# Two stages of a decoder with their groups skewed: four gated experts, weighed ahead of the down product, and local attention

### What does this kernel compute?

```python
        B, S, D = x.shape
        xf = x.reshape(-1, D)
        probs = jax.nn.softmax(xf @ gate, axis=-1)
        w, idx = jax.lax.top_k(probs, TOP_K)
        w = w / jnp.sum(w, axis=-1, keepdims=True)
        oh = jax.nn.one_hot(idx, N_EXPERTS, dtype=xf.dtype)
        comb = jnp.einsum('nk,nke->ne', w, oh)
        out = jnp.zeros_like(xf)
        for e in range(N_EXPERTS):
            h = jax.nn.silu(xf @ w1[e]) * (xf @ w3[e])
            out = out + comb[:, e:e + 1] * (h @ w2[e])
        return out.reshape(B, S, D)
    x = x + _attention(_rmsnorm(x, g1), wq, wk, wv, wo)
```

```python
    B, T, H = inputs.shape
    K = KERNEL_SIZE
    pl, pr = _pad_amounts(K)
    x_pad = jnp.pad(inputs, ((0, 0), (pl, pr), (0, 0)))
    idx = jnp.arange(T)[:, None] + jnp.arange(K)[None, :]
    proj = x_pad @ w2
    local_proj = proj[:, idx]
    q = inputs @ w1
    score = jnp.squeeze(jnp.tanh(local_proj + q[:, :, None, :]) @ v, -1)
    weight = jax.nn.softmax(score, axis=-1)
    local = x_pad[:, idx]
    output = jnp.einsum('btk,btkh->bth', weight, local)
    return output
```

### Which lines change?

In the experts stage the groups are written out and skewed: the norm, the transposition, the router and the twelve slots of one group are placed among the slots of another. The router's weights are split into three BF16 parts, transposed, and spread over the 128 partitions by one BF16 product for each expert. VectorE multiplies each slot's inner values with the spread weights, and the down product has its operands swapped: the weights are the stationary side, the 400 columns of the slot are moved, and all twelve slots add up in one bank. Its result is copied by ScalarE, transposed by TensorE and added to X; GpSimd adds Z to X ahead of that. ScalarE makes the normalised rows and the columns that VectorE made before.

```diff
+    E = EXPERTS1
+    w2 = w[p + "w2"].reshape(E, HIDDEN1, 128, C).transpose(2, 0, 1, 3)
+    expert_of = np.zeros((3, E, E, 128), np.float32)
+    for e in range(E):
+        expert_of[:, e, e, :] = 1.0
     return [("g2", w[p + "g2"][:, None]), ("gate", w[p + "gate"]), ("w1", w[p + "w1"].transpose(1, 0, 2)),
-            ("w3", w[p + "w3"].transpose(1, 0, 2)), ("w2", w2)]
+            ("w3", w[p + "w3"].transpose(1, 0, 2)), ("w2", w2), ("expert_of", expert_of.reshape(3 * E, E * 128))]
...
+    KEEP, SLOTS, PARTS = 2, E * J, 3 * E
...
+            def split(g):
+                if g >= 1:
+                    dve.wait_ge(choice_turned.sem, choice_turned.at(g - 1))
+                src = chosen_w
+                for k in range(3):
+                    dve.drain()
+                    nc.vector.tensor_copy(half16[k][:, :, :], src[:, :, :])
+                    dve.drain()
+                    last = nc.vector.tensor_copy(parts[:, :, k * E:(k + 1) * E], half16[k][:, :, :])
+                    if k < 2:
+                        dve.drain()
+                        nc.vector.tensor_tensor(rest[:, :, :], src[:, :, :], parts[:, :, k * E:(k + 1) * E], ALU.subtract)
+                        src = rest
+                last.then_inc(chosen.sem, 1)
+
+            def weigh(g, k):
+                dve.wait_ge(silu_ready.sem, silu_ready.at(g, k))
+                dve.wait_ge(up_made.sem, up_made.at(g, k))
+                nc.vector.tensor_tensor(product[k % 2][:, :], silu[k % 2][:, :], up_ps[k % 2][:, 0:TOK], ALU.mult).then_inc(up_read.sem, 1)
+                dve.drain()
+                dve.wait_ge(spread_made.sem, spread_made.at(g, k // J))
+                if g >= 1 or k >= 2:
+                    dve.wait_ge(y_made.sem, y_made.at(g, k - 2))
+                nc.vector.tensor_tensor(h[k % 2][:, :], product[k % 2][:, :], spread_ps[:, 0:TOK], ALU.mult).then_inc(h_ready.sem, 1)
...
-
-                for e in range(E):
-                    for j in range(J):
-                        k = e * J + j
-                        dve.wait_ge(silu_ready.sem, silu_ready.at(g, k))
-                        dve.wait_ge(up_made.sem, up_made.at(g, k))
-                        if e >= 2 and j == 0:
-                            dve.wait_ge(y_made.sem, y_made.at(g, e - 2))
-                        nc.vector.tensor_tensor(h[e % 2][:, j, :], silu[k % 2][:, :], bank[4 + k % 2][:, 0:TOK], ALU.mult).then_inc(h_ready.sem, 1)
-                    if e >= 1:
-                        weigh(e - 1)
-                weigh(E - 1)
-                dve.drain()
-                nc.vector.tensor_tensor(acc[:, :, :], acc[:, :, :], group(Z, g), ALU.add)
-                dve.drain()
-                nc.vector.tensor_tensor(group(X, g), group(X, g), acc[:, :, :], ALU.add)
+            nc.vector.tensor_copy(expert_of[:, :], w("expert_of")).then_inc(tables_ready.sem, 1)
+            for k in range(4):
+                route(0, k)
+            statistics(1)
+            for g in range(GROUPS):
+                for k in range(SLOTS):
+                    weigh(g, k)
+                    if g >= 1 and k == 2:
+                        add_output(g - 1)
+                    if g + 1 < GROUPS and 6 <= k < 10:
+                        route(g + 1, k - 6)
+                    if g + 2 < GROUPS and k == 10:
+                        statistics(g + 2)
+            add_output(GROUPS - 1)
...
+            def ahead(g, k):
+                if k >= SLOTS:
+                    g, k = g + 1, k - SLOTS
+                if g < GROUPS:
+                    e, j = divmod(k, J)
+                    if g >= 1 or k >= 2:
+                        pe.wait_ge(silu_ready.sem, silu_ready.at(g, k - 2))
+                    nc.tensor.matmul(gate_ps[k % 2][:, 0:TOK], w1[:, e, j * 128:(j + 1) * 128], cols[g % 2][:, :], start=True, stop=True).then_inc(gate_made.sem, 1)
+                    if g >= 1 or k >= 2:
+                        pe.wait_ge(up_read.sem, up_read.at(g, k - 2))
+                    nc.tensor.matmul(up_ps[k % 2][:, 0:TOK], w3[:, e, j * 128:(j + 1) * 128], cols[g % 2][:, :], start=True, stop=True).then_inc(up_made.sem, 1)
+
+            def spread(g, e):
+                if e == 0:
+                    pe.wait_ge(choice_ready.sem, choice_ready.at(g))
+                if g >= 1 or e >= 1:
+                    pe.wait_ge(h_ready.sem, h_ready.at(g, e * J - 1))
+                nc.tensor.matmul(spread_ps[:, 0:TOK], expert_of[:, e * 128:(e + 1) * 128], choice16[g % 2][:, :], start=True, stop=True).then_inc(spread_made.sem, 1)
+
+            def down(g, k):
+                if g >= 1 and k == 0:
+                    pe.wait_ge(yT_ready.sem, yT_ready.at(g - 1))
+                pe.wait_ge(h_ready.sem, h_ready.at(g, k))
+                nc.tensor.matmul(acc_ps[:, 0:TOK], w2[:, k, :], h[k % 2][:, :], start=(k == 0), stop=(k == SLOTS - 1)).then_inc(y_made.sem, 1)
...
+            turn_x(0)
+            make_logits(0)
+            turn_choice(0)
+            ahead(0, 0)
+            ahead(0, 1)
+            spread(0, 0)
+            for g in range(GROUPS):
+                for k in range(SLOTS):
+                    ahead(g, k + 2)
+                    if k % J == J - 1 and k + 1 < SLOTS:
+                        spread(g, (k + 1) // J)
+                    elif k == SLOTS - 1 and g + 1 < GROUPS:
+                        spread(g + 1, 0)
+                    down(g, k)
+                    if g >= 1 and k == 1:
+                        turn_y(g - 1)
+                    if g + 1 < GROUPS:
+                        if k == 3:
+                            turn_x(g + 1)
+                        elif k == 5:
+                            make_logits(g + 1)
+                        elif k == 9:
+                            turn_choice(g + 1)
...
+            def gate(g, k):
+                act.wait_ge(gate_made.sem, gate_made.at(g, k))
+                if g >= 1 or k >= 2:
+                    act.wait_ge(up_read.sem, up_read.at(g, k - 2))
+                nc.scalar.activation(silu[k % 2][:, :], gate_ps[k % 2][:, 0:TOK], ACT.Silu).then_inc(silu_ready.sem, 1)
+
+            def copy_y(g):
+                act.wait_ge(y_made.sem, y_made.at(g, SLOTS - 1))
+                if g >= 1:
+                    act.wait_ge(y_turned.sem, y_turned.at(g - 1))
+                nc.scalar.copy(yT[:, :], acc_ps[:, 0:TOK]).then_inc(yT_ready.sem, 1)
+
+            normalise(0)
+            copy_cols(0)
+            exponentials(0)
+            normalise(1)
+            copy_choice(0)
+            for g in range(GROUPS):
+                for k in range(SLOTS):
+                    gate(g, k)
+                    if g >= 1 and k == 0:
+                        copy_y(g - 1)
+                    if g + 1 < GROUPS:
+                        if k == 4:
+                            copy_cols(g + 1)
+                        elif k == 7:
+                            exponentials(g + 1)
+                        elif k == 10:
+                            copy_choice(g + 1)
+                    if g + 2 < GROUPS and k == 11:
+                        normalise(g + 2)
+            copy_y(GROUPS - 1)
```

```diff
 def pack_local(w):
-    return [("w1", w["L3_attn_w1"]), ("w2", w["L3_attn_w2"]), ("v_among_zeros", np.pad(w["L3_attn_v"], ((0, 0), (TAPS - 1, TAPS - 1))))]
+    return [("w1", w["L3_attn_w1"]), ("w2", w["L3_attn_w2"]), ("v_among_zeros", np.pad(w["L3_attn_v"], ((0, 0), (127, 127))))]
...
+            for g in range(GROUPS + 1):
+                more = g < GROUPS
+                if more:
+                    tap_sums(g, 0)
+                if g >= 2:
+                    add_output(g - 2)
+                if more:
+                    tap_sums(g, 1)
+                if g >= 1:
+                    shift(g - 1)
+                if more:
+                    tap_sums(g, 2)
+                if g >= 1:
+                    divide(g - 1)
+                if more:
+                    tap_sums(g, 3)
+                if g + 2 < GROUPS:
+                    statistics(g + 2)
+            add_output(GROUPS - 1)
 
...
+            def score_taps(g, r):
+                if r == 0 and g >= 2:
+                    pe.wait_ge(score_copied.sem, score_copied.at(g - 2))
+                pe.wait_ge(tanh_done.sem, tanh_done.at(g, r))
+                for i in range(TAP_RUNS):
+
+                    k = r * TAP_RUNS + i
+                    last = nc.tensor.matmul(tap_ps[g % 2][:, 0:TOK], w("v_among_zeros")[:, 127 - k:255 - k], th[r][:, i, :, :].rearrange("p u t -> p (u t)"),
+                                            start=(k == 0), stop=(k == TAPS - 1))
+                last.then_inc(scored.sem, 1)
...
+                    last = nc.tensor.matmul(out_ps[0:T, u * C:(u + 1) * C], bandT[:, u, :], rows[g % 3][:, u, :], start=True, stop=True)
                 last.then_inc(out_made.sem, 1)
+
+            turn_x(0)
+            project(0)
+            for g in range(GROUPS + 1):
+                more, ahead = g < GROUPS, g + 1 < GROUPS
+                if more:
```

(163 more changed lines are left out.)

222 lines of the change are left out of this document (145 added, 77 removed).

### What does the profiler show before the change?

One profiled execution on the slowest core, in us unless ns is written; L12 is line 12 of the kernel. 1 busy time (PEld: TensorE's weight loads), 2 busy tenths in 40 slices (PEclk: granted clock), 3 DMA queues, 4 the chain that ended last, 5 costly groups with the idle time before them and its releaser, 6 DMA issues. The chain is left out here.

```text
span 4940.2 us, 73186 instructions
## 1 busy us (share of the span) xinstructions
PE 4042.8 (82%) x24668; PEld 2139.5 (43%) x24668; DVE 2780.6 (56%) x6724; ACT 1812.2 (37%) x2762; POOL 1097.8 (22%) x1034
## 2 busy tenths in 40 slices
PE   5777799999986659999967877885568699999984
PEld 2344344444445434444434555443134344444442
DVE  5655666566545546666635444335346566666646
ACT  2254344444432215555533210233144244444433
POOL 5845212212200121111023100000036322222111
PEclk8888799999997759999988886886679699999996
DMA  1000000000000110000000000220000000000000
GB/s 40 1 6 1 23 7 9 6 6 9 3 24 0 12 22 11 11 11 8 8 20 1 3 2 0 45 48 22 5 8 1 21 10 6 6 9 6 6 8 7
DMA packets 112812, 56.30 MB, mean 11 GB/s; under 512 B 102686, under 2 KB 108126, under 8 KB 111582
## 3 DMA queue, kind: packets, MB, share of 16 engines
q1 hardware_dynamic: 112606, 53.59, 4.6%
HBM read 51.06 MB, written 1.98 MB: 11 GB/s over the span
## 5 line engine op out<-in xcount | busy, mean ns | idle before, releaser
L1910 DVE TENSOR_REDUCE L_cross_score_max_parts<-L_cross_scores 128x1 f32<-128x512 f32 (+1 forms) x1344 | 814.6, 652 | 534.2 <-PE L_cross_scores L2056 525.8
L2169 ACT ACTIVATE L_cross_expsT<-L_cross_scoresT 128x800 f32<-128x800 f32 x768 | 608.2, 835 | 723.3 <-PE L_cross_scoresT L2071 723.1
L2071 PE MATMUL L_cross_scoresT<-L_cross_q,L_cross_keys 64*128 64x400 f32 x3072 | 618.8, 512 | 22.2 <-DMA L_cross_q<-L_cross_max_by_tile 22.2
L2080 PE MATMUL L_cross_attended<-L_cross_expsT,L_cross_z 128*64 128x400 f32 x3072 | 603.6, 514 | 0.0
L2426 DVE TENSOR_REDUCE L_cross_score_max_parts<-L_cross_scores 128x1 f32<-128x512 f32 (+1 forms) x672 | 410.4, 652 | 209.6 <-PE L_cross_scores L2528 203.0
L2661 ACT ACTIVATE L_cross_expsT<-L_cross_scoresT 128x800 f32<-128x800 f32 x352 | 275.5, 835 | 281.4 <-PE L_cross_scoresT L2543 281.4
L2056 PE MATMUL L_cross_scores<-L_cross_keys_half,L_cross_q_half 64*128 64x512 f16 (+1 forms) x1344 | 339.8, 379 | 32.3 <-DVE L_cross_score_max_parts L1910 25.1
L2071 PEld LDWEIGHTS L_cross_scoresT<-L_cross_q,L_cross_keys 64*128 64x128 f32 x3072 | 286.0, 190 | 163.6 <-issue 50.2
L2080 PEld LDWEIGHTS L_cross_attended<-L_cross_expsT,L_cross_z 128*64 128x64 f32 x3072 | 186.9, 136 | 226.5 <-issue 186.0
L2056 PEld LDWEIGHTS L_cross_scores<-L_cross_keys_half,L_cross_q_half 64*128 64x128 f16 x1344 | 91.8, 93 | 440.9 <-DVE L_cross_score_max_parts L1910 306.4
L174 POOL TENSOR_TENSOR L_cross_x_norm_rstd<-L_cross_x_norm_var_eps,_cross_x_norm_minus_half 100x1 f32<-100x1 f32 x48 | 26.8, 558 | 904.2 <-DVE L_cross_x_norm_var_eps L147 904.2
(11 more groups left out here) (654 smaller groups left out, 7070.2 us busy)
## 6 DMA issues: line engine op xcount, KB each, us to landing
L_cross_ctx<-ctx_rows SPq DMA_DIRECT2D x48, 352.0 KB
L_cross_ctxT<-ctx_cols SPq DMA_DIRECT2D x32, 361.0 KB, 4.1
weights<-L_self_weights_in SPq DMA_DIRECT2D x2, 1218.0 KB, 6.0
weights<-L_experts_weights_in SPq DMA_DIRECT2D x1, 2306.5 KB, 8.9
weights<-L_cross_weights_in SPq DMA_DIRECT2D x2, 1153.0 KB, 5.2
weights<-L_experts_weights_in SPq DMA_DIRECT2D x1, 2199.0 KB, 8.7
weights<-L_rwkv_weights_in SPq DMA_DIRECT2D x1, 1700.5 KB, 14.1
weights<-L_mlp_weights_in SPq DMA_DIRECT2D x2, 643.5 KB, 3.9
```

The lines of the kernel that those rows point to most:

```text
L1910: nc.vector.tensor_reduce(top3[:, at, k:k + 1], s_ps[s][:, 0:width], AX.X, ALU.max).then_inc(s_read.sem, 1)
L2071: last = nc.tensor.matmul(t_ps[n % 2][:, s, 0:GROUP], keys[i][on, c * 128:(c + 1) * 128], q[i][on, f * GROUP:(f + 1) * GROUP], start=True, ...
L2080: last = nc.tensor.matmul(o_ps[64 * s:64 * s + 64, 0:GROUP], z[i][:, c, 0, :], p[n % 4][:, s, :], start=(c == 0), stop=(c == STEPS_UNIT - 1))
L2169: nc.scalar.activation(p[n % 4][:, :, :], t_ps[n % 2][:, :, 0:GROUP], ACT.Exp, scale=scale).then_inc(exp_done.sem, 1)
```

### What were the times without the change?

| what | before |
|---|---|
| median of 3 executions | 4929.93 us (4926.79 to 4934.56) |
| profiled execution, its own time | 4942.02 us |
| span of the profile | 4940.2 us |
| TensorE busy with matmuls | 4042.8 us, 82% |
| VectorE busy | 2780.6 us, 56% |
| ScalarE busy | 1812.2 us, 37% |
| GpSimd busy | 1097.8 us, 22% |
| first and last SiLU of the experts stage | 2781.9 and 2919.9 us |
| first and last tanh of local attention | 3461.6 and 3592.3 us |
| TensorE busy, local attention, 3494 to 3533 us | 21.25 of 39 us, granted clock 0.72 |

### What happened to the run time?

Change in run time: -1.0%.

The changed kernel took 4882.31 us (median of 4 executions, 4876.24 to 4887.55) beside 4932.25 us of the kernel before on the same chip. The ratio is 0.9897 with a 95% interval of 0.9877 to 0.9917, so 50 us less, 41 to 61 by the interval. The profiled execution took 4876.24 us.

What follows compares the result with a forecast made beforehand. Both stages were taken as bound by a group's turn, not an engine; experts at 141 us (15 saved) and local attention at 115 (44 saved) gave together 59 us less, 4871 us, range 4842 to 4898.

Steps and rivals of the forecast that it cites:

- Bound by the turn of a group, not by an engine: Both stages before the change: a group takes 39 us in the experts stage (156 in all), 39.75 in local attention (159).
- TensorE would become the experts stage's bound: Experts stage: with norm, router and sum laid beside another group's slots, TensorE's products set the time.
- 29 us of work a group: Experts stage, TensorE: 16.6 us gate and up products, 8.3 down products, about 4 transpositions, logits and spreading.
- put at 141 us: Experts stage: four groups of 31 us, less 3 for the last, plus 15 ahead and 5 behind; 15 saved.
- A group was put at 31 us: Experts stage: 29 us of TensorE work plus 2 for VectorE's second multiplication and the router in four slots.
- The 15 us ahead of the first slot: Experts stage: 15 us added ahead of the four groups in the stage's sum.
- 33 us for the last group and its end: Experts stage: the last group at 31 us less 3, plus 5 us behind it.
- the down product was put at 8.3 us a group in place of 11: Experts stage, TensorE: 12 down products a group at 0.69 us each, 8.3 us; before, 44.1 / 4 = 11.
- The router among four slots: Experts stage: the router falls into four neighbouring slots; with VectorE's second multiplication it adds 2 us a group.
- put at 115 us: Local attention: 14 us ahead, 18 for the first group, three of 24 and 11 behind; 44 saved.
- the 24 us of the three later groups: Local attention: TensorE needs 11 us of scores and some 5 more, idles some 5 behind ScalarE's copies, partly lower clock.
- The way to slower: Experts stage: VectorE's longer slots hold TensorE's down products, clock stays low, 28 us more, 4958 us; slower 0.03.

### Why was the prediction right?

The forecast was 4871 us, 59 less, within 4842 to 4898; the kernel took 4882.31, 50 less. The direction and the mechanism were right. That the sum came out within 9 us was luck, since two errors went against each other: the gain of the two stages was put 11 us too low (59 beside 70.4), and a loss of some 20 us in a stage that the diff doesn't touch was not in the sum at all. With either error alone the time would still have lain in the range.

- **The main cause of the gain** is the skew: a group's norm, router, tail and waits lie beside another group's products. With local attention's groups put back in turn and all else of the change kept, that stage took 159.8 us, nearly as before the change (160.4); skewed it takes 109.3. With the experts stage's groups put back in turn it took 178.4 us beside 137.0 skewed and 156.3 before. "Bound by the turn of a group, not by an engine" was the right reading of the profile before. That TensorE would become the experts stage's bound was right too: from the first SiLU on it is busy 27.4 to 27.9 us of every 29 to 29.6, where 29 us of work a group were forecast.
- **The experts stage** was put at 141 us and took 137.0. A group was put at 31 us; GpSimd's variances of two neighbouring groups lie 2848.08 - 2817.48 = 30.6 us apart. The 15 us ahead of the first slot was too little (the first SiLU comes at 19.9 us), and 33 us for the last group and its end was too much: it has no next group's work beside it, and from its first SiLU at 2881.1 us to the next stage it took 25.5 us. One term was taken wrongly: the down product was put at 8.3 us a group in place of 11, but 8.3 counts 0.69 us from one product to the next, while 11 is the busy time of its records, which overlap their neighbours' (the changed stage's lines add up to 141.5 us where TensorE is busy 118.2). By the same view as the 11 it takes 10.5 us now, 41.9 us in the whole stage beside 44.1, so the fewer, longer moves saved some 2 us of it. The router among four slots does hold TensorE, but briefly: it waits 1.1 us at most for the router's last part, 3.2 us in three groups, as this view of TensorE's waits in the changed kernel shows (2790 to 2905 us):

```profile
PE L_experts_bank L3065 <- DVE L_experts_weights_parts L2989: 3.2, 3, 1.1
PE L_experts_bank L3075 <- ACT L_experts_silu L3158: 1.6, 3, 1.0
```

- **Local attention** was put at 115 us (14 ahead, 18 for the first group, three times 24, 11 behind) and took 109.3: 14.2 ahead, then 20.9, 24.8, 20.5 and 17.2 up to the turning of the last scores, and 11.7 behind. The mis-sized term is the 24 us of the three later groups, 72 us together, which took 62.5. It took two things to stay for all of them: ScalarE's copies ahead of the tanh that TensorE needs next (some 5 us of idle time a group) and a lower clock in part of each group. The waits for tanh behind such copies did stay, 3.9 us in the second group and 5.3 in the third. But from 3489 us on all scores ran at the upper clock of 2.4 GHz (granted clock 1.00, eight records in 2.95 us, where they had taken up to 4.65 behind a wait at 0.62 to 0.64), and the last group has no next group's copies beside it.
- **The way to slower** (VectorE's second multiplication holds TensorE back and its clock stays low) did not come: from the first SiLU on the granted clock of the changed experts stage is 1.00 in each of four windows of some 29 us, where it was 0.84 to 0.95 before, and VectorE idles 36 us before the two multiplications.
- **What was missing from the sum** is the step from "these two stages" to "the kernel". VectorE's program became longer ahead of the last cross attention, whose hardware loop the diff doesn't touch. In the changed kernel 36 packets of instructions came in during that stage in place of 6, VectorE stood still for 24 us, up to 2.9 us at a time and in each of the loop's six returns, without waiting for anything that the profile shows, and the stage took 904.5 us. With 40 memsets that write a tile nothing reads put into VectorE's program ahead of it, where VectorE waits anyway, it was 6 packets, 1.5 us of such stops at these statistics and 884.3 us, and the kernel was 71 us faster than before (63 to 79) in place of 50 (41 to 61). In all eight profiled kernels, the four with 36 packets took 904.5 to 909.2 us for the stage, the four with 6 or 7 took 883.2 to 895.1. TensorE's idle time in it, 50.7 to 52.4 us against 34.9 to 39.6, is the part that goes with the packets; the rest is its busy time, which also moves where no packets differ. The Trainium skill, "Runtime: NRT & Kernel Launch", section "Instruction fetch mechanics", says that a taken branch to a target outside the small window of instructions that an engine holds makes it fetch before it goes on. The trace agrees as far as it goes: packets and stops come together, and the stops come with each return of the loop (36 packets with 24 us of stops, 6 with 1.5); that the branch sets them off no run here shows. The same section names this as a reason why kernels prefer full unrolling; here two unrolled stages brought the fetch into another stage's loop.

What stays open: by which rule of place a loop falls on the one side or the other. With local attention changed alone VectorE's code is also longer than before, and the loop kept 6 packets, against what was expected. The profiled execution of the kernel before took 895.1 us for that stage with 6 packets, where three others took 883.2 to 886.9; TensorE's busy time is 4.5 to 7.2 us of the difference (855.5 us beside 848.3 to 851.0) and its idle time the rest, and the cause of both is open. Open is also how much of the experts stage's gain the skew would bring without the weighing ahead of the down product.

### What carries over to other kernels?

Where a stage's groups run in line and no engine is full, place one group's norm, router and tail among another group's products, and size it by the engine that becomes the bound plus the waits between engines that stay (here for ScalarE's tanh behind its copies). A change that costs time while groups run in line can be part of a gain once the skew hides it (the experts stage: 22 us more with its groups in turn, 19 us less skewed), so the two are to be judged together. After any change that lengthens an engine's program, compare the lengths of the untouched stages and the packets on the instruction queues in each: a hardware loop further on can start to fetch its code in every turn, and here 40 idle instructions ahead of it undid that. Read TensorE's busy time and granted clock beside the length, since an untouched stage also moved by up to 13 us between profiles with no packet more.

### What did the runs show of the hardware that was not expected?

- Forty one-column memsets on VectorE, in time in which it waited anyway, made the kernel about 20 us faster than the changed one: they move the code of a later loop, whose stage went from 36 packets of instructions to 6 and from 904.5 to 884.3 us.
- Waits of the same length were followed by different clocks. In the changed local attention a wait of 2.02 us ahead of 3470.01 us was followed by eight score records in 4.65 us at a granted clock of 0.62, and one of 2.02 us ahead of 3494.75 us by eight in 2.95 us at 1.00. What parts them stays open.
- Score products with 16 or 128 stationary columns took nearly the same time (eight records in 2.86 and 2.95 us at a granted clock of 1.00, the stage 108.4 and 109.3 us), though the stage's weight loads were busy for 26.4 and 42.1 us: they lie beside the matmuls.
